# A layer kernel's three-term fp32r products become plain fp32 products, and its convolution reads PSUM in place

### Which function is being tuned?

```python
proj = xn @ in_proj_w.T                       # 512 -> 18560 columns, float32
gate, xBC, dt = split(proj)                   # 8192, 8192 + 2*8*128, 128
xBC = silu(causal_conv(xBC, conv_w, 4 taps) + conv_b)
hs, Bm, Cm = split(xBC)
y = ssd(hs, -exp(A_log), Bm, Cm, D, dt)       # chunked scan, 128 heads of 64
g = y * silu(gate)
g = g * rsqrt(mean over each group of g*g + EPS) * norm_w
out = x + (g @ out_w.T) * silu(ffn(xn))
```

### Which lines change?

Every large product is done on the plain fp32 operands, one matmul where there were three, and everything that made the high and low parts is gone. Weights are loaded straight into a ring of 6 tiles. The copy `raw` is gone: VectorE reads the shifted projection from PSUM banks 0 and 1 as one line, so the next tile that takes these banks waits until all three taps are done (`conv`) where it waited for the first tap (`tap_out`). In a group the first half of tile 1 is projected after the last `intra` and `inter` of the group before, where it was ahead of them. The core of the diff:

```diff
             def project(g, n, h):
-                need(pe, w_hi, g, n + 1)
-                need(pe, w_lo, g, n + 1)
+                need(pe, ring_in[n % RING], g, 16 * (n // RING + 1))
                 if n == 0 or (n >= 4 and n % 2 == 0):
                     need(pe, z_done, g, n - 4 + h + 1 if n else h - 1)
                 else:
                     t = {1: 0, 2: 1}.get(n, 2 + (n - 3) // 2)
-                    need(pe, tap_out, g, 2 * t + h + 1)
+                    need(pe, conv, g, 3 * t + 3)
                 for k in range(KT):
-                    for wt, xt in split_terms(wh, wl, xnh, xnl):
-                        mm = pe.matmul(bank(h), wt[:, n % 3, k * P:(k + 1) * P], xt[:, k, sl(h)],
-                                       start=i == 0, stop=i == 3 * KT - 1)
+                    mm = pe.matmul(bank(h), wring[:, n % RING, k * P:(k + 1) * P], xnT[:, k, sl(h)],
+                                   start=k == 0, stop=k == KT - 1)
                 did(mm, projected)
...
             def output(g, m, back):
-                    for gt, wt in split_terms(ghi, g_low(p, m), ow_high(p), ow_low(p)):
-                        mm = pe.matmul(bank(OUT_BANKS[m % 4]), gt, wt, start=i == 0, stop=i == 3 * NP - 1)
+                for p in range(NP):
+                    mm = pe.matmul(bank(OUT_BANKS[m % 4]), gT[:, p, chunk(m)], ow[:, p, :],
+                                   start=p == 0, stop=p == NP - 1)
...
             def group(g, first):
-                project(g, 1, 0)
                 if not first:
                     intra(g, NP - 1, 1, 1)
                     inter(g, NP - 1, 1, 1)
+                project(g, 1, 0)
                 project(g, 1, 1)
...
             def take(g, t, n, h):
-                did(act.copy(raw[:, K - 1 + h * HALF:K - 1 + (h + 1) * HALF], bank(h)), raw_out)
                 did(act.activation(acc[:, sl(h)], bank(h), ACT.Identity, bias=par[:, K:K + 1],
                                    scale=par[:, K - 1:K]), tap_out)
...
             def convolve(g, t):
-                    did(dve.scalar_tensor_tensor(acc[:, :], raw[:, K - 1 - k:K - 1 - k + L],
-                                                 par[:, K - 1 - k:K - k], acc[:, :], ALU.mult, ALU.add), conv)
+                    did(dve.scalar_tensor_tensor(acc[:, k:], line[:, 0:L - k],
+                                                 par[:, K - 1 - k:K - k], acc[:, k:], ALU.mult, ALU.add), conv)
```

More of the change, by code:

```diff
@@ L38 @@
 NT = 2 + 2 * NP
-AHEAD = 3
+RING = 6
 EPS = 1e-5
@@ L42, with prologue @@
 LORA_SCALE = 2.0
[L45 to L57, removed]
+def prologue(nc, d, xnT, c, wring, wring_in, stored, cpar_early):
     with ExitStack() as ctx:
@@ L72, in prologue @@
         rstd = sb("rstd", [P, NC])
-        wdt, wdth, wdtl = sb("wdt", [P, KT * P]), sb("wdth", [P, KT * P], F32R), sb("wdtl", [P, KT * P], F32R)
+        wdt = sb("wdt", [P, KT * P])
         RA = E_ * R_ + E_
-        wra, wrah, wral = sb("wra", [P, KT * RA]), sb("wrah", [P, KT * RA], F32R), sb("wral", [P, KT * RA], F32R)
-        wb, wbh, wbl = sb("wb", [P, KT * HID]), sb("wbh", [P, KT * HID], F32R), sb("wbl", [P, KT * HID], F32R)
+        wra = sb("wra", [P, KT * RA])
+        wb = sb("wb", [P, KT * HID])
         bt = sb("bt", [P, HID])
@@ L112, in prologue @@
         s_stat, s_ve, s_rstd, s_xn = sem("stat"), sem("ve_s"), sem("rstd_s"), sem("xn")
-        s_hi, s_lo = sem("wsplit_hi"), sem("wsplit_lo")
-        s_xh, s_xl = sem("xn_hi"), sem("xn_lo")
+        s_xt = sem("xn_turned")
         s_fill = sem("p_fill")
@@ L120, in prologue @@
         s_ff, s_th, s_f2 = sem("ff_sum"), sem("ff_tanh"), sem("ff_done")
-        s_aw, s_ah, s_al = [sem("ahead_in0"), sem("ahead_in1")], sem("ahead_hi"), sem("ahead_lo")
         block = ctx.enter_context(nc.Block())
@@ L144, in made @@
             eng.wait_ge(s_fill, number[kind, i] + 1)
[L146 to L149, removed]
         @block.sync
@@ L163, in _ @@
             sp.dma_start(c["cpar"][:, :, :], d["cpar"][0]).then_inc(cpar_early, 16)
[L164 to L167, removed]
+            for n in range(RING):
+                sp.dma_start(wring[:, n, :], d["wt"][n]).then_inc(wring_in[n], 16)
             sp.wait_ge(s_da, 4)
@@ L193, in _ @@
                 pool.memset(iot[:, e:e + 1], float(e)).then_inc(s_const, 1)
-            pool.wait_ge(s_hi, 1)
-            pool.tensor_tensor(wdtl[:, :], wdt[:, :], wdth[:, :], ALU.subtract).then_inc(s_lo, 1)
             for b in range(2):
@@ L199, in _ @@
                 pool.tensor_tensor(rstd[:, hb], ve[:, hb], mhalf[:, hb], ALU.pow).then_inc(s_rstd, 1)
[L200 to L205, removed]
             pool.memset(c["tri"][:, :], 1.0).then_inc(s_const, 1)
@@ L217, in _, with sum_over @@
         def _(pe):
-            def three(out, terms):
+            def sum_over(out, terms, first=True, last=True):
                 for i, (wt, xt) in enumerate(terms):
-                    mm = pe.matmul(out, wt, xt, start=i == 0, stop=i == 3 * KT - 1)
+                    mm = pe.matmul(out, wt, xt, start=first and i == 0, stop=last and i == len(terms) - 1)
                 return mm
@@ L237, in dt_ @@
                 if h == 0:
[L238 to L241, removed]
+                    pe.wait_ge(s_wd, 16)
+                    pe.wait_ge(s_xt, NC)
+                return sum_over(bank("dt", h), [(wdt[:, k * P:(k + 1) * P], xnT[:, k, h * HALF:(h + 1) * HALF])
+                                                for k in range(KT)])
             def router_(m):
                 if m == 0:
-                    pe.wait_ge(s_lo, 2)
+                    pe.wait_ge(s_wr, 16)
                 if m == 6:
                     pe.wait_ge(s_dv, 4)
-                return three(bank("router", m)[:, 0:RA], [(xt[:, k, m * P:(m + 1) * P], wt[:, k * RA:(k + 1) * RA])
-                                                          for k in range(KT)
-                                                          for wt, xt in split_terms(wrah, wral, xnh, xnl)])
+                return sum_over(bank("router", m)[:, 0:RA],
+                                [(xnT[:, k, m * P:(m + 1) * P], wra[:, k * RA:(k + 1) * RA]) for k in range(KT)])
             def base_(m):
                 if m == 0:
-                    pe.wait_ge(s_lo, 3)
+                    pe.wait_ge(s_wb, 16)
                 if m < 6:
@@ L258, in base_ @@
                     pe.wait_ge(s_ff, m - 5)
[L259 to L263, removed]
+                return sum_over(bank("base", m), [(xnT[:, k, m * P:(m + 1) * P], wb[:, k * HID:(k + 1) * HID])
+                                                  for k in range(KT)], last=False)
             def hT_(f):
@@ L291, in first_ @@
                 if h == 0:
-                    pe.wait_ge(s_al, 1)
+                    pe.wait_ge(wring_in[0], 16)
                 pe.wait_ge(s_T, 3 + h)
-                _, wh, wl = w
-                return three(bank("first", h), [(wt[:, 0, k * P:(k + 1) * P], xt[:, k, h * HALF:(h + 1) * HALF])
-                                                for k in range(KT) for wt, xt in split_terms(wh, wl, xnh, xnl)])
+                return sum_over(bank("first", h), [(wring[:, 0, k * P:(k + 1) * P],
+                                                    xnT[:, k, h * HALF:(h + 1) * HALF]) for k in range(KT)])
             steps = {"first": first_, "x": x_, "dt": dt_, "router": router_, "base": base_, "hT": hT_, "ffn": ffn_, "T": T_}
@@ L303, in _ @@
         def _(act):
[L304 to L308, removed]
             for m in range(NC):
                 made(act, "x", m)
[L311 to L314, removed]
+                act.copy(xnT[:, :, m * P:(m + 1) * P],
+                         bank("x", m).rearrange("p (k t) -> p k t", k=KT)).then_inc(s_xt, 1)
             def tanh(m):
@@ L320, in tanh @@
                 act.activation(th[:, m % 2, :], ff[:, m, :], ACT.Tanh, scale=0.5).then_inc(s_th, 1)
-            def ahead(n):
-                act.wait_ge(s_aw[n % 2], 16 * (n // 2 + 1))
-                act.copy(w[1][:, n, :], w[0][:, n % 2, :]).then_inc(s_ah, 1)
             act.wait_ge(s_par, 16)
@@ L338, in _ @@
             act.activation(ex[:, :, :], ex[:, :, :], ACT.Exp).then_inc(s_rx, 1)
-            for n in range(AHEAD):
-                ahead(n)
             for f in range(2):
@@ L375, in _ @@
                                   ALU.subtract, ALU.mult).then_inc(s_xn, 1)
-            for m in range(NC):
-                lo_part(dve, m)
             dve.wait_ge(s_par, 16)
@@ L476, in _, with mixer @@
             factor(NC - 1)
-def mixer(nc, d, xnh, xnl, c, w, stored, cpar_early):
+def mixer(nc, d, xnT, c, wring, wring_in, stored, cpar_early):
     with ExitStack() as ctx:
@@ L493, in mixer @@
         ps = c["ps"]
-        wraw, wh, wl = w
-        (gT, gT_r), (ow, ow_r) = c["gT"], c["ow"]
+        gT, ow = c["gT"], c["ow"]
         ident, tri, ones, mhalf, one_head = (c[n] for n in ("ident", "tri", "ones", "mhalf", "one_head"))
@@ L501, in mixer @@
         cg = sb("cg", [P, L], F32R)
```

(164 more changed lines are left out.)

### Where does the old version spend its time?

How to read it: one execution, slowest core, us unless ns; L and a number is a source line. 1 busy time by engine, 2 the same in 40 slices (tenths; PEclk the granted TensorE clock), 3 DMA queues, 4 the chain that set the end, 5 groups by cost and what they waited for, 6 DMA issues and landing times.

```text
span 1944.6 us, 33017 instructions
## 1 busy us (share of the span) xinstructions
PE 1775.9 (91%) x10240; PEld 1464.8 (75%) x10240; DVE 1607.9 (83%) x2373; ACT 1212.5 (62%) x2607; POOL 1017.2 (52%) x657
## 2 busy tenths in 40 slices
PE   6799899999899889999899898999899998999878
PEld 6577777877787777877788777887778777787767
DVE  7679996799949998599986999589995999859994
ACT  3277773777637676477746676377664677457671
POOL 2236662466605665166633666156661566426664
PEclk9999999999999999999999999999999999999999
DMA  2410100200111000100001001110011100010003
GB/s 104 130 63 23 28 23 9 77 23 28 28 54 28 23 29 21 66 23 28 24 15 71 28 23 27 33 50 28 23 27 60 28 23 29 15 66 28 28 7 130
DMA packets 45083, 76.28 MB, mean 39 GB/s; under 512 B 16736, under 2 KB 18784, under 8 KB 43744
## 3 DMA queue, kind: packets, MB, share of 16 engines
q1 hardware_dynamic: 44896, 73.97, 12.0%
HBM read 67.14 MB, written 6.82 MB: 38 GB/s over the span
## 4 chain that ended last, share of the span: by engine, by line
PE 41%; DVE 34%; issue 11%; ACT 8%; DVEq 1%; POOL 0%; ACTq 0%; DMA 0%; POOLq 0%; SPq 0%
DVE acc L1114 18%; PE ps L781 16%; PE ps L809 13%; DVE prev L1172 6%; DVE lm L1181 5%; PE ps L857 3%; PE ps L844 3%; ACT lm L975 2%; ACT zb L967 2%; PE ps L835 2%; PE ps L881 2%; PE ps L870 1%; DVE ow_r L1204 1%; DVE gT_r L1210 1%; ACT wh L948 1%
## 5 line engine op out<-in xcount | busy, mean ns | idle before, releaser
L781 PE MATMUL ps<-xnT_hi,wh 128*128 128x512 f32 x1152 | 479.3, 416 | 25.1 <-issue 13.6
L1114 DVE SCALAR_TENSOR_TENSOR acc<-raw,cpar,acc 128x1024 f32<-128x1024 f32 x216 | 419.1, 1940 | 49.1 <-ACT acc L957 44.0
L781 PE MATMUL ps<-xnT_lo,wh 128*128 128x512 f32 x1152 | 455.7, 396 | 0.0
L781 PE MATMUL ps<-xnT_hi,wl 128*128 128x512 f32 x1152 | 455.4, 395 | 0.0
L698 POOL TENSOR_TENSOR gT<-y,zb 128x512 f32<-128x512 f32 x128 | 246.0, 1922 | 299.6 <-DVE y L1197 299.6
L975 ACT ACTIVATE lm<-ps,sTg 128x128 f32<-128x128 f32 x1024 | 290.9, 374 | 111.9 <-PE ps L844 110.5
L677 POOL TENSOR_TENSOR wl<-wraw,wh 128x512 fp32r<-128x512 f32 x144 | 252.0, 1750 | 152.9 <-ACT wh L948 152.9
L962 ACT ACTIVATE th<-acc 128x1024 f32<-128x1024 f32 x80 | 84.7, 1058 | 388.8 <-DVE acc L1114 388.8
L781 PEld LDWEIGHTS ps<-xnT_hi,wh 128*128 128x128 f32 x1152 | 220.3, 191 | 81.0 <-issue 27.8
L683 POOL TENSOR_TENSOR xdl<-xdt,sTg 128x512 f32<-128x512 f32 x128 | 137.4, 1073 | 266.4 <-DVE xdt L1153 266.4
L781 PEld LDWEIGHTS ps<-xnT_hi,wl 128*128 128x128 f32 x1152 | 219.8, 191 | 50.7
(11 more groups left out here) (220 smaller groups left out, 3309.9 us busy)
## 6 DMA issues: line engine op xcount, KB each, us to landing
wraw<-wt_in SPq DMA_DIRECT2D x147, 256.0 KB, 2.6
ow<-owt_in SPq DMA_DIRECT2D x8, 2048.0 KB, 7.4
xin<-x_in SPq DMA_DIRECT2D x8, 256.0 KB, 4.9
ffn_factor<-ff SPq DMA_DIRECT2D x8, 256.0 KB, 4.6
xc<-ffn_factor SPq DMA_DIRECT2D x8, 256.0 KB, 2.9
xc<-x_in SPq DMA_DIRECT2D x8, 256.0 KB, 3.0
out<-th SPq DMA_DIRECT2D x8, 256.0 KB, 2.0
token_scalars<-sT SPq DMA_DIRECT2D x1, 1536.0 KB, 5.7
```

Source lines behind the costliest of these rows:

```text
L781: mm = pe.matmul(bank(h), wt[:, n % 3, k * P:(k + 1) * P], xt[:, k, sl(h)], start=i == 0, stop=i == 3 * KT - 1)
L1114: did(dve.scalar_tensor_tensor(acc[:, :], raw[:, K - 1 - k:K - 1 - k + L], par[:, K - 1 - k:K - k], acc[:, :], ALU.mult, ALU.add), conv)
```

### How fast was the old version?

| | |
|---|---|
| Median of 3 runs | 1935.5 us (1930.54 to 1944.66) |
| Profiled execution: its own time, its span | 1944.66 us, 1944.6 us |
| PE (matmul) busy | 1775.9 us, 91% |
| VectorE busy | 1607.9 us, 83% |
| ScalarE busy | 1212.5 us, 62% |
| GpSimd busy | 1017.2 us, 52% |
| Chain that ended last, by engine | PE 41%, DVE 34%, issue 11%, ACT 8% |
| Chain, by line | conv taps L1114 18%, projection L781 16%, output product L809 13% |
| Mean of one: a tap L1114 (216), a projection matmul L781 (3456) | 1940 ns, 395 to 416 ns |

### What happened to the run time?

The edit cost 28.7% of the run time.

The changed kernel takes 2495.1 us (median of 4 runs, 2489.92 to 2500.95) against 1938.74 us: a ratio of 1.287, with a 95% interval of 1.283 to 1.291. It is slower by 556 us, and the range of the prediction ended at 2440 us. The profiled execution has a span of 2490.7 us.

The account below looks back on a forecast made before the run. TensorE and VectorE were taken to bound the kernel together. Seven stages add 34 us and the stretch between groups 20: 54 a group, 430 in eight, less some 10 in the prologue; 1935 + 420 is about 2350 us (2240 to 2440).

Parts of the forecast that it names:

- 4.2 us of idle TensorE: In each stage, TensorE waits while VectorE carries (1.5 us) and convolves (3.8 us), only `intra` (1.1 us) filling; some 2 idle before.
- Its other reading of the stage: In a stage of 21.3 us before the change, TensorE and VectorE are each busy over 20 us.
- the taps at 1.25 us from PSUM: A VectorE tap over 1024 columns costs about 1.25 us where one from `raw` takes 1.94; three save 2 us.
- a stage of 26 us: Each stage grows by about 5 us to 26; seven stages a group make 34 us.
- The price of a plain fp32 product: On TensorE, 0.89 us against 0.70 for three fp32r terms, so about 0.2 us more per product.
- the products' 3.2 us: In a stage, 16 products at about 0.2 us more each make TensorE 3.2 us slower.
- 19 for dearer products: Between groups, 64 output products and some 32 projections add 19 us.
- 12 for waits ahead of tile 1: Between groups, waits for combining and convolution ahead of tile 1 add about 12 us.
- 12 for the splits that fall away: Between groups, the splits' removal gives back about 12 us of the 82 us before.
- The prologue: At the kernel's start, the removed splits give back some 10 us.
- The strongest way to end not slower: Plain fp32 matmuls at 0.65 us in long rows, VectorE free of GpSimd's interference, stage 20 us: about 1900 us; chance faster 0.02.

### Why the kernel became slower, and where the prediction was off

**The main cause: the next tile waits for the whole convolution, because the taps read the PSUM banks that it needs.** With the copy to SBUF put back, and all products left in plain fp32, the kernel took 2062.07 us (1.073 of the kernel before) where the whole change took 2495.1 us (1.287). So 433 of 556 us hang on that wait (some 410 by the ratios, as the two runs had chips on which the kernel before took 1919.8 and 1938.7 us). The convolution from PSUM alone, with the three fp32r terms kept, already took 2321.75 us, 1.208. The wait costs twice: TensorE stands idle for 4.47 us in each of 56 stages, while VectorE carries the state and adds the three taps, and then it starts the gate's projection at a lowered clock.

**Direction: right, and for the right reason.** The prediction forecast slower, because the gate's projection must wait for the taps. It put 4.2 us of idle TensorE into each stage, some 2 us of which had been idle before; the trace shows 4.47, and 2.43 before (21.10 less 18.67). Its other reading of the stage, both engines busy for over 20 us, was too high: 18.67 us for TensorE and 19.93 for VectorE. It put the taps at 1.25 us from PSUM; they took 1.28.

**What failed: the sum had no term for TensorE's clock after the idle time.** The prediction charged the wait with its own length and took each projection behind it at full pace: a stage of 26 us, 2350 us in all, at most 2440. The stage took 27.35 us, of which 1.96 us are the half tile behind the wait (5.40 us for 3.44) at a mean clock of 0.69. In the group shown, seven such halves lose 6.67 + 6.01 + 5 x 5.40 - 7 x 3.44 = 15.6 us, and tile 1, the next group's C tile, at 10.15 us for 6.87, another 3.3: 19 us. Over the whole trace, the median half tile has 3.01 us from the start of its first record to that of its eighth, and all halves together are 135 us above that, nearly all of it in the 66 that stand behind a wait. That is most of the 145 us by which 2350 was too low. That it is the clock was shown by filling the wait with five unused matmuls a stage: the clock stayed at 1.00, the half tile took 3.68 us, and the kernel fell to 2397.5 us with more work in it. That run recovers 98 us (76 by the ratios, as the two figures come from two chips) and not 135: by the same count its halves still lose 27 us, and the unfilled way to tile 1 became some 2 us longer in a group. The Trainium skill tells of this under "HAM oscillation — how this bites in real kernels" in TensorE: Matmul & The Clock Gate, where each tile's matmuls start at half clock behind a wait for a load; the trace agrees, with VectorE in the place of the load: behind the wait the mean clock was 0.55 in a group's first stage and 0.69 in later ones.

The kernel before did give a warning, though not in the rows that the prediction used. In the stage from 1110.3 to 1131.4 us the clock was 1.00. In the next one TensorE stood idle for 2.26 us, the clock was 0.66 from 1139.4 to 1142.5 us, and eight `inter` matmuls took 2.00 us where they otherwise take 1.09:

```profile
1056.48 1.09 PE ps L881 x8
...
1140.51 2.00 PE ps L881 x8
```

At the group's end, behind 2.02 us of idle time, a half tile took 4.28 us (968.41 to 972.69) where one takes 2.77.

**The price of a plain fp32 product: somewhat over-sized.** The prediction took 0.89 against 0.70 us, by dividing merged rows whose last record's pipeline time is in the sum (5.42 us by six, which is 0.90, and 2.79 by four). In long rows four products take 3.44 us against 2.77 us for their twelve fp32r terms, 0.86 against 0.69, so 0.17 us more and not 0.2. The Trainium skill, in FP8 and Floating Point Precision under "TensorE Precision Notes", gives true fp32 four passes through the array; the trace agrees if an fp32r term is one pass: a product is two records of 0.43 us, and a term takes 0.23.

**Where that price goes: in the stages, into time that was idle.** The prediction set 2 us of a stage's old idle time against the new wait and charged the products' 3.2 us beside it, which makes 26 us; without the lowered clock that is about what the stage took (25.65 us). Apart, the two are seen better: in the kernel before TensorE was busy for 18.67 us of a stage of 21.10 us, and with the dearer products but the copy back in place it is busy for all of a stage of 21.10 us. The products alone fill time in which TensorE had waited for VectorE. What they cost, 142 us (2062.07 against 1919.82), falls between groups: one group takes 245.9 us for 228.8, and over seven groups the mean is 15.2 us more (counted from the product of the norm's variance in the first group, at 297.4 us, to that in the eighth, at 2013.7, where the kernel before had 295.9 and 1905.5). There the output product's rows are full: its last four chunks take 27.47 us for 22.25.

**Between groups: right in size, by luck.** The prediction added 20 us to the 82 us from the last stage's combining to the next group's first gate projection: 19 for dearer products and 12 for waits ahead of tile 1, less 12 for the splits that fall away. The stretch became 1337.38 - 1226.89 = 110.5 us, 28.6 more. Of these, 4.47 us are the first stage's wait for its taps, which the prediction counted with the stages, and 3.3 us are the lowered clock at tile 1; some 21 are left. But they are made up otherwise. TensorE had been idle for only 2.45 us of the 82, so the end of the splits had no 12 us to give back. Its own work grew by some 14 us and not 19 (it was busy for 96.8 us where it had been for 79.5, less the 3.3), and its idle time ahead of tile 1, 2.02 and 7.22 us, is 6.8 us more and not 12. The errors cancelled. The prologue gave back some 4 us, by the start of the first tap (85.2 us for 89.3), where the prediction had 10.

**The strongest way to end not slower, plain fp32 matmuls at 0.65 us in long rows and a stage of 20 us: wrong.** The matmuls took 0.86 us in rows of 64 records. A stage took 21.10 us even with the copy back, where TensorE was busy for all of it.

### What carries over to other kernels?

A copy out of PSUM that looks like waste may be what frees the bank: before it is removed, count how long the bank's readers hold it, and whether TensorE's next work, in its written order, needs that bank. A new wait on TensorE of a few microseconds is to be charged with its length and with the slow matmuls behind it, here 4.5 us plus 2 to 3 us. Work added to an engine that waits each stage for another may cost nothing there; price it stage by stage, not by its sum.

### What did the runs show of the hardware that was not expected?

- Five matmuls whose results nobody reads, put into a 4.5 us wait, made the kernel 98 us faster (76 by the ratios of two chips), since the projection behind them then ran at a clock of 1.00 and not 0.69.
- A tap of about 1023 columns from PSUM took 1.276 to 1.284 us in all 216 cases. From SBUF, with the same operation, it took a mean of 1.94 us in the kernel before and 1.63 us with the copy put back, when GpSimd had 718.5 us of work left and not 1017.2. The traces show what goes with it. The SBUF taps that no GpSimd tensor operation overlapped in time took 1.28 to 1.29 us, every one (26 before, 102 with the copy back, the B tiles' taps counted in). Those that one overlapped took 1.28 to 2.39 us, a mean of 2.04 and 1.92. The PSUM taps took 1.28 us with GpSimd beside them or not (124 and 116 cases). So SBUF as a source is not slow here by itself, and it is slow only in taps that run beside GpSimd; no run takes GpSimd away alone.
